# Transposes of a fused attention and feed-forward kernel: from TensorE to DMA transfers

### Which function is being tuned?

```python
xn = layernorm(x)
# attention branch: 16 heads of 32, chunks of 128 tokens, ternary weights
h = rmsnorm(xn, qkv_norm_w);  q, k, v = h @ ternary(qkv_w).T
scores = q k^T * mask            # decay mask exp(-s*(t-s')) per head, within a chunk
o = scale * (scores @ v + (q * lam_t) @ S)
S = lam_T * S + (k * lam_rev)^T v        # state carried from chunk to chunk
attn = rmsnorm(rmsnorm(o, norm_w), proj_norm_w) @ ternary(proj_w).T
# feed-forward branch, hidden width 2048
ffn = (silu(xn @ w_gate.T) * (xn @ w_up.T)) @ w_down.T
out = x + attn + ffn
```

### What was edited?

In the steady blocks KT and ZT, and in all blocks TX and TH for the next block, leave TensorE. ScalarE and VectorE now split the untransposed tile into two f16 halves side by side in SBUF (in the space of the weight staging buffer, free after the first block), and one transposing DMA per tile, issued by SyncE, writes both halves transposed. TensorE's products wait on the transfers' semaphores. The list is rearranged: k is prepared one step ahead, x and h items move (XT issues the first two x transposes after the last up product), and the norm's scaling becomes an item of its own (NZ). The transposes that prepare the very first block, and KT and ZT of block 0, stay on TensorE.

```diff
-def attention(fill, inner, head):
...
-    seq = [("Q", 0), ("K", 0), ("V", 0), ("V", 1)] + f(head)
+    seq = [("Q", 0), ("K", 0), ("V", 0), ("V", 1)] + [("KT", 0)] * (not first) + f(head)
     for s in range(STEPS):
         after, last = s == GROUPS, s + 1 == STEPS
         a, b, c, d, n = inner(s)
-        seq += [("SC", s, 0)] + f(a) + [("KT", s)] + [("NR", 0)] * after + [("ST", 0)] * last + f(b)
-        seq += [("KV", s), ("O", s, 0)] + [("XN", 0)] * last + [("SC", s, 1)]
+        seq += [("SC", s, 0)] + [("XN", 0)] * (s + 2 == STEPS) + [("TH", 0), ("TH", 1)] * last + f(a) + [("KT", s)] * first + [("NR", 0)] * after + f(b)
+        seq += [("KV", s), ("O", s, 0)] + [("NZ", 0)] * after
+        seq += [("TX", 0), ("TX", 1)] * (s + 2 == STEPS) + [("SC", s, 1)]
         if not last:
             seq += [("Q", s + 1), ("K", s + 1)]
-        seq += [("ZT", 0)] * after + f(c) + [("PJ", 0), ("ZT", 1)] * after + f(d) + [("O", s, 1)]
-        seq += [("PJ", 1)] * after
+        seq += [("ZT", 0)] * after + [("ZT", 1)] * (after and not first) + f(c) + [("KT", s + 1)] * (not first and not last)
+        seq += [("PJ", 0), ("ZT", 1)] * (after and first) + [("PJ", 0)] * (s == GROUPS + 1 and not first) + f(d)
+        seq += [("ST", 0)] * (s == GROUPS + 1) + [("O", s, 1)]
+        seq += [("PJ", 1)] * (s == GROUPS + (not first))
         if s + 1 == GROUPS:
             seq += [("V", 2), ("NA", 0), ("V", 3), ("NA", 1)]
         seq += f(n)
-    seq += [("TX", 0), ("TX", 1), ("NA", 2), *f(1), ("NA", 3), *f(1), ("NR", 1), ("TH", 0), ("TH", 1), *f(1),
-            ("ZT", 2), ("ST", 1), *f(1), ("PJ", 2), ("ZT", 3), ("XN", 1), *f(1), ("TX", 2), ("TX", 3), ("PJ", 3), *f(1),
-            ("TH", 2), ("TH", 3)]
+    seq += [("XT", 0), ("NA", 2), *f(1), ("NA", 3), *f(1), ("NR", 1), ("ST", 1), ("NZ", 1), *f(1), ("ZT", 2), ("ZT", 3)]
+    seq += [("XN", 1), *f(1), ("TX", 2), ("TX", 3), *f(1), ("TH", 2), ("TH", 3), *f(2), ("PJ", 2), ("PJ", 3)]
...
     def tensor_item(e, it, blk):
         kind = it[0]
+        if kind in ("KT", "ZT") and not isinstance(blk, int) or kind in ("TX", "TH") and not ahead(blk):
+            return
...
-            e.wait_ge(ve["TH"].sem, ve["TH"].at(blk, c + 1 - 4))
+            if isinstance(blk, int):
+                e.wait_ge(ve["TH"].sem, ve["TH"].at(-1, c + 1))
+            else:
+                e.wait_ge(moved_h[c].sem, moved_h[c].at(blk, 0))
...
-            e.wait_ge(ve["KT"].sem, ve["KT"].at(blk, s + 1))
+            if isinstance(blk, int):
+                kt = kt_0
+                e.wait_ge(ve["KT"].sem, ve["KT"].at(blk, s + 1))
+            else:
+                kt = kt_1
+                e.wait_ge(moved_k.sem, moved_k.at(blk, 16 * (s + 1)))
...
-            e.wait_ge(ve["Z"].sem, ve["Z"].at(blk, c + 1))
-            products(bank[:, :], [z[n][:, k, :] for k in range(KT) for n in range(2)],
+            if isinstance(blk, int):
+                e.wait_ge(ve["Z"].sem, ve["Z"].at(blk, c + 1))
+            else:
+                e.wait_ge(moved_z[c % 2].sem, moved_z[c % 2].at(blk, 16 * (c // 2 + 1)))
+            z = z_parts(blk, c)
+            products(bank[:, :], [z[:, KT * n + k, :] for k in range(KT) for n in range(2)],
...
-            if (kind, h) == ("G", 0):
-                e.wait_ge(ve["TX"].sem, ve["TX"].at(blk, 0))
+            if (kind, h) == ("G", 0) and isinstance(blk, int):
+                e.wait_ge(ve["TX"].sem, ve["TX"].at(-1, TPB))
+            elif (kind, h) == ("G", 0):
+                for c in range(TPB):
+                    e.wait_ge(moved_x[c].sem, moved_x[c].at(blk, 0))
...
         elif kind == "KT":
-            e.wait_ge(pe["KT"].sem, pe["KT"].at(blk, it[1] + 1))
-            e.activation(kt[0], bank_of(it, blk)[:, 0:HALF], ACT.Copy).then_inc(ac["KT"].sem, 1)
+            if isinstance(blk, int):
+                e.wait_ge(pe["KT"].sem, pe["KT"].at(blk, it[1] + 1))
+                e.activation(kt_0[0], bank_of(it, blk)[:, 0:HALF], ACT.Copy).then_inc(ac["KT"].sem, 1)
+            else:
+                e.wait_ge(ve["K"].sem, ve["K"].at(blk, it[1] + 1))
+                e.activation(k_src[:, 0:HALF], kl[:, :], ACT.Copy).then_inc(ac["KT"].sem, 1)
...
-            e.wait_ge(pe["ZT"].sem, pe["ZT"].at(blk, c + 1))
-            e.activation(z[0][:, :, :], bank_of(it, blk)[:, :].rearrange("p (k t) -> p k t", k=KT), ACT.Copy)\
-                .then_inc(ac["Z"].sem, 1)
+            if isinstance(blk, int):
+                e.wait_ge(pe["ZT"].sem, pe["ZT"].at(blk, c + 1))
+                if c == 3:
+                    e.wait_ge(*cut(len(PIECES) - 1))
+                e.activation(z_parts(blk, c)[:, 0:KT, :], bank_of(it, blk)[:, :].rearrange("p (k t) -> p k t", k=KT), ACT.Copy)\
+                    .then_inc(ac["Z"].sem, 1)
+            else:
+                e.wait_ge(ve["ZN"].sem, ve["ZN"].at(blk, c + 1))
+                e.activation(z_src[c % 2][:, 0:D], o[:, c % 2, :], ACT.Copy).then_inc(ac["Z"].sem, 1)
         elif kind in ("TX", "TH"):
             c = it[1]
-            dst, scale = (xt, X_SCALE) if kind == "TX" else (ht, 1.0)
+            scale = X_SCALE if kind == "TX" else 1.0
+            if not ahead(blk):
+                made, src, moved = ((ve["XN"], x_src, moved_x) if kind == "TX" else (ve["H"], h_src, moved_h))
+                e.wait_ge(made.sem, made.at(blk, c + 1))
+                if c >= 2:
+                    e.wait_ge(moved[c - 2].sem, moved[c - 2].at(blk, 16))
+                elif isinstance(blk, int) and (kind, c) == ("TX", 0):
+                    e.wait_ge(*cut(len(PIECES) - 2))
+                e.activation(src[c % 2][:, 0:D], x_tile(blk, c), ACT.Copy, scale=scale).then_inc(ac[kind].sem, 1)
...
-            lo(kt[1], bank_of(it, blk)[:, 0:HALF], 1.0, kt[0], ac["KT"], s + 1).then_inc(ve["KT"].sem, 1)
+            if isinstance(blk, int):
+                lo(kt_0[1], bank_of(it, blk)[:, 0:HALF], 1.0, kt_0[0], ac["KT"], s + 1).then_inc(ve["KT"].sem, 1)
+            else:
+                lo(k_src[:, HALF:2 * HALF], kl[:, :], 1.0, k_src[:, 0:HALF], ac["KT"], s + 1).then_inc(ve["KT"].sem, 1)
...
-            lo(z[1][:, :, :], bank_of(it, blk)[:, :].rearrange("p (k t) -> p k t", k=KT), 1.0, z[0][:, :, :],
-               ac["Z"], c + 1).then_inc(ve["Z"].sem, 1)
+            if isinstance(blk, int):
+                z = z_parts(blk, c)
+                lo(z[:, KT:2 * KT, :], bank_of(it, blk)[:, :].rearrange("p (k t) -> p k t", k=KT), 1.0, z[:, 0:KT, :], ac["Z"], c + 1).then_inc(ve["Z"].sem, 1)
+            else:
+                lo(z_src[c % 2][:, D:2 * D], o[:, c % 2, :], 1.0, z_src[c % 2][:, 0:D], ac["Z"], c + 1)\
+                    .then_inc(ve["Z"].sem, 1)
...
             t = x_tile(blk, c)
+            lo(x_src[c % 2][:, D:2 * D], t, X_SCALE, x_src[c % 2][:, 0:D], ac["TX"], c + 1).then_inc(ve["TX"].sem, 1)
             e.scalar_tensor_tensor(out=t, in0=t, scalar=rs[:, 1, c % 2:c % 2 + 1],
                                    in1=qn_b[:, :], op0=ALU.mult, op1=ALU.mult).then_inc(ve["H"].sem, 1)
...
+            lo(h_src[c % 2][:, D:2 * D], x_tile(blk, c), 1.0, h_src[c % 2][:, 0:D], ac["TH"], c + 1)\
+                .then_inc(ve["TH"].sem, 1)
...
-                    elif kind == "TH" and n < 2:
-                        load_x(e, blk, row, n + 2)
+                    elif kind == "TH":
+                        e.wait_ge(ve["TH"].sem, ve["TH"].at(blk, n + 1))
+                        e.sem_inc(sp_turn, 1)
+                        e.dma_start_transpose(ht_parts[:, :, P * n:P * (n + 1)], h_src[n % 2]).then_inc(moved_h[n].sem, 16)
+                        if n < 2:
+                            load_x(e, blk, row, n + 2)
+                    elif kind == "XT":
+                        e.wait_ge(pe["U"].sem, pe["U"].at(blk, HT))
+                        e.sem_inc(sp_turn, 1)
+                        for c in range(2):
+                            e.dma_start_transpose(xt_parts[:, :, P * c:P * (c + 1)], x_src[c]).then_inc(moved_x[c].sem, 16)
+                    elif kind == "TX" and n >= 2:
+                        e.wait_ge(ve["TX"].sem, ve["TX"].at(blk, n + 1))
+                        e.sem_inc(sp_turn, 1)
+                        e.dma_start_transpose(xt_parts[:, :, P * n:P * (n + 1)], x_src[n % 2]).then_inc(moved_x[n].sem, 16)
+                    elif kind == "KT" and not isinstance(blk, int):
+                        e.wait_ge(ve["KT"].sem, ve["KT"].at(blk, n + 1))
+                        e.sem_inc(sp_turn, 1)
+                        e.dma_start_transpose(kt_parts.rearrange("p (a f) -> p a f", a=4), k_src).then_inc(moved_k.sem, 16)
+                    elif kind == "ZT" and not isinstance(blk, int):
+                        e.wait_ge(ve["Z"].sem, ve["Z"].at(blk, n + 1))
+                        e.sem_inc(sp_turn, 1)
+                        e.dma_start_transpose(z_parts(blk, n), z_src[n % 2]).then_inc(moved_z[n % 2].sem, 16)
```

(76 more changed lines are left out.)

### Where does the old version spend its time?

How to read it: one execution, slowest core, us unless ns; L and a number is a source line. 1 busy time by engine, 2 the same in 40 slices (tenths; PEclk the granted TensorE clock), 3 DMA queues, 4 the chain that set the end, 5 groups by cost and what they waited for, 6 DMA issues and landing times.

```text
span 1503.8 us, 25054 instructions
## 1 busy us (share of the span) xinstructions
PE 1423.7 (95%) x9392; PEld 791.3 (53%) x9392; DVE 958.2 (64%) x1919; ACT 472.2 (31%) x890; POOL 124.0 (8%) x137
## 2 busy tenths in 40 slices
PE   4778789999999999999999999999999999999998
PEld 2345345555555555555555555555555555555554
DVE  8878677556665557556585555755566565755657
ACT  6545442322322322223222222232232322222222
POOL 5752220000000000000000000000000000000000
PEclk9989899999999999999999999999999999999999
DMA  6132201200020000200002000110002000020001
GB/s 273 56 115 83 78 22 46 71 23 19 14 96 22 22 22 25 91 24 22 22 34 73 25 18 22 62 56 22 22 18 89 27 22 19 30 86 22 22 22 43
DMA packets 72583, 70.58 MB, mean 47 GB/s; under 512 B 7968, under 2 KB 57120, under 8 KB 70816
## 3 DMA queue, kind: packets, MB, share of 16 engines
q1 hardware_dynamic: 72192, 68.97, 13.9%
q10 hardware_dynamic: 288, 0.01, 0.0%
HBM read 35.40 MB, written 8.39 MB: 29 GB/s over the span
## 4 chain that ended last, share of the span: by engine, by line
PE 72%; DVE 17%; ACT 4%; issue 4%; POOL 2%; DMA 1%; SPq 1%; DVEq 0%; ACTq 0%
PE bank L417 68%; PE bank L454 2%; DVE arena L665 1%; DVE small L1068 1%; DVE sg L721 1%; DVE arena L581 1%; DVE sm L617 1%; DVE sm_lo L581 1%; PE bank L501 1%; DVE arena L678 1%; DVE xt_lo L582 1%; ACT arena L569 1%; POOL small L737 1%; ACT stage L935 1%; DVE arena L652 1%
## 5 line engine op out<-in xcount | busy, mean ns | idle before, releaser
L417 PE MATMUL bank<-wd_hi,arena 128*128 128x512 f16 x1024 | 327.6, 383 | 7.8 <-POOL wd_lo L886 6.3
L417 PE MATMUL bank<-xt_hi,wg_hi 128*128 128x512 f16 x512 | 195.6, 382 | 2.4 <-DVE wg_lo L1092 2.3
L417 PE MATMUL bank<-xt_hi,wu_hi 128*128 128x512 f16 x512 | 194.1, 379 | 3.2 <-DVE sg L721 3.2
L417 PE MATMUL bank<-wd_lo,arena 128*128 128x512 f16 x512 | 195.9, 383 | 0.0
L417 PE MATMUL bank<-xt_lo,wg_hi 128*128 128x512 f16 x512 | 195.5, 382 | 0.0
L417 PE MATMUL bank<-xt_hi,wg_lo 128*128 128x512 f16 x512 | 195.4, 382 | 0.0
L417 PE MATMUL bank<-xt_hi,wu_lo 128*128 128x512 f16 x512 | 194.0, 379 | 0.0
L417 PE MATMUL bank<-xt_lo,wu_hi 128*128 128x512 f16 x512 | 194.0, 379 | 0.0
L721 DVE SCALAR_TENSOR_TENSOR sg<-bank,small,sg 128x512 f32<-128x512 f32 x128 | 95.9, 749 | 135.6 <-PE bank L417 135.6
L569 ACT ACTIVATE arena<-sg 128x512 f16<-128x512 f32 x128 | 80.6, 630 | 321.1 <-DVE sg L721 321.1
L678 DVE SCALAR_TENSOR_TENSOR arena<-bank,small,arena 128x512 f32<-128x512 f32 x160 | 119.8, 749 | 90.8 <-PE bank L417 84.8
(11 more groups left out here) (174 smaller groups left out, 2153.4 us busy)
## 6 DMA issues: line engine op xcount, KB each, us to landing
q_stack<-q_parts SPq DMA_DIRECT2D x192, 64.0 KB, 2.2
k_stack<-k_parts SPq DMA_DIRECT2D x192, 64.0 KB, 2.2
xin<-x SPq DMA_DIRECT2D x34, 256.0 KB, 4.5
arena<-x SPq DMA_DIRECT2D x8, 1024.0 KB, 5.4
out<-arena SPq DMA_DIRECT2D x32, 256.0 KB, 2.0
stage<-gate_t SPq DMA_DIRECT2D x4, 1024.0 KB, 5.3
stage<-up_t SPq DMA_DIRECT2D x4, 1024.0 KB, 4.7
stage<-down_t SPq DMA_DIRECT2D x4, 1024.0 KB, 4.8
```

The costliest lines, as they stand in the source:

```text
L417: last = e.matmul(dst, a, b, start=start and n == 0, stop=stop and n == len(lhs) - 1)
```

### How fast was the old version?

| | |
|---|---|
| median of 3 runs | 1504.89 us (1503.9 to 1541.01) |
| the profiled execution, its time | 1505.63 us |
| its span in the profile | 1503.8 us |
| TensorE busy | 1423.7 us (95%), 9392 matmuls |
| VectorE / ScalarE / GpSimd busy | 958.2 (64%) / 472.2 (31%) / 124.0 (8%) |
| granted TensorE clock, mean | 0.989 |
| main DMA queue | 68.97 MB, 13.9% of 16 engines |

### Faster or slower?

New time over old: 0.9648, so faster.

The changed kernel takes 1451.35 us (median; 1450.45 to 1452.19) against 1504.55 us for the kernel before; the ratio is 0.9648, 95% interval 0.9629 to 0.9667: about 53 us faster. The 1541.01 us in the table of before is one execution in a slower state, which the ratio leaves out. The profiled execution spans 1450.1 us, against 1503.8 us before.

What follows compares the result with a forecast made beforehand. TensorE was taken to set the pace in steady blocks. From 1505 us, 480 removed transposes took 53 us and stalls added 10 us, giving 1462 us, range 1444 to 1530.

Steps and rivals of the forecast that it cites:

- Eight transposes hold TensorE 0.11 us each; 64 a block are 7.0 us.: TensorE, steady blocks: removing 64 f32 transposes (32 for x and h, 16 for k, 16 for z) saves 7.0 us a block.
- The splits move from PSUM to SBUF at an unchanged sum.: ScalarE and VectorE: the f16 splits read SBUF instead of PSUM, and their summed time stays unchanged.
- I allow 1 to 2 us of stall a block, 10 us in all.: Steady block's end: the transposing transfers are mostly hidden but stall TensorE 1 to 2 us a block; 10 us added.
- the sum: Whole kernel: 1505 us before, less 53 us for 480 removed transposes, plus 10 us of stall, gives 1462 us.
- The first block loses 32 transposes, 3.5 us.: First block: only the 32 transposes of x and h leave TensorE, counted as a gain within the 53 us.
- Eight transfers at 2.0 to 4.5 us take 16 to 36 us, against about 36 us to the scores.: Block's end: eight x, z, x, h transfers precede the q and k stacks the first scores need; mostly hidden.
- If a transpose occupies the queue for 6 us, the time is about 1565 us.: Strongest way to slower: eight 256 KB transposes plus stacks overrun the slack by 16 us a block, 112 us over seven.

### Why was the prediction right, and where its terms were off?

The main cause of the result: TensorE was the engine that everything waited for in the steady blocks, and the change takes 64 transposes per block off it while the transfers that replace them land behind other work. With the transposes put back on TensorE as dummies that nothing waits for, and all else as changed, a steady block took 176.45 us, against 169.0 in the changed kernel and 177.4 before: 7.45 of the 8.4 us gained are time on TensorE. The kernel took 1502.95 us, the time of before within the interval (0.998 to 1.0001).

**"Eight transposes hold TensorE 0.11 us each; 64 a block are 7.0 us."** Right: 64 dummies lengthened a block by 7.45 us, 0.116 us each. The price is read from the step between starts (eight transposes from 1296.33 to 1297.24 us in the profile before) and not from the mean length of one (276 ns for the dummies), which overlaps the next: 64 at that price would be 18 us a block, and the dummies cost 7.45.

**"The splits move from PSUM to SBUF at an unchanged sum."** Right: VectorE 958.2 before and 953.5 us after, ScalarE 472.2 and 476.9 us.

**"I allow 1 to 2 us of stall a block, 10 us in all."** This is the term that failed in the steady blocks. The transfers caused no such stall, and waits even went: over 900 us of steady blocks TensorE's listed waits fell from 11.8 to 6.5 us. Two waits of 1.1 us a block on VectorE disappeared, one at the block's end and one in mid-block; shorter ones, of at most 0.7 us, stand in their place. With the dummies back, a block was still 0.95 us shorter than before. A steady block is 8.4 us shorter in all, 177.4 to 169.0; the sum had 7.0 less 1 to 2.

**"The first block loses 32 transposes, 3.5 us."** Wrong in sign: the first block ends 4.4 us later. There VectorE, ScalarE and GpSimd still cut the weights, and in the changed kernel TensorE's time is not what counts (32 dummies put into it cost nothing). What the sum left out is the new order: the change also moved the statistics, the normalisation and the splits of the next x and h from the block's tail into its last attention steps, among work of VectorE and ScalarE that TensorE waits for. With only that put back in the first block, the first steady block started 8.5 us earlier, which is 4.1 us earlier than in the kernel before, and the kernel took 1444.75 us. Whether VectorE's or ScalarE's moved items cost the time stays open. Together: from the first steady block to the end 58.1 us went where the sum had 39 (49 less 10 of stall), and the first block lost 4.4 where the sum had a gain of 3.5. The first error is 19 us, the second 8 us the other way, and the 11 us between them separate the forecast of 1462 us from 1451 us. That it came so near is in part luck: the two errors go against each other.

**"Eight transfers at 2.0 to 4.5 us take 16 to 36 us, against about 36 us to the scores."** Right that they are hidden, with less room than it sounds. The scores come 35.4 us after the first of the eight (1253.09 to 1288.47 us). The transposes land in 3.2 to 3.7 us, but hold the queue only 1.25 us each, so landings overlap; and for 11.7 us of the time the queue waits for z. The Trainium skill (Advanced Engine Details and Errata, "X-Bar Transpose (TRN2)") says that "TRN2 transpose DMAs are as fast as regular DMAs". In landing the trace is not far from it (3.2 to 3.7 us, against 4.6 us for a 256 KB load and, for a 256 KB store, 2.0 us before and 3.6 us beside the transposes). In rate and in time on the issuing queue it does not agree: two transposes alone moved 189 GB/s with the DMA engines busy all the time, against 330 GB/s for the queue of the kernel before (68.97 MB in 13.9% of 1503.8 us, an estimate), and one held the queue 1.25 us, against 0.35 to 0.43 us for a plain transfer of the same size.

**"If a transpose occupies the queue for 6 us, the time is about 1565 us."** It occupies the queue for 1.25 us, but the mechanism is real and near. Cutting every transpose in two, with the same bytes, doubled the time that transposes hold the queue and took the kernel to 1509.56 us, its whole gain lost: the first scores of a block then waited 4.0 to 4.95 us for their stacks, and TensorE ran at the lower clock for some microseconds after. At the block with 4.95 us the stacks went out 6.6 us later relative to the first x transpose (34.26 instead of 27.64 us after it), so an estimated 1.7 us of the delay was slack.

### What carries over to other kernels?

Price an instruction on a saturated engine by the step between starts in the timeline, and multiply by the blocks in which that engine is what others wait for; in a stage with another limit the same removal can gain nothing, and the reordering that comes with it can cost. Work that moves to a DMA queue was free here as long as its issues fitted between the queue's own deadlines: count the time that each holds the queue up to the first consumer behind it. At the sizes of this kernel, 64 to 256 KB, that time went by the number of transposes and not by their bytes, so few large ones beat many small ones.

### What did the runs show of the hardware that was not expected?

- A transposing DMA within SBUF holds the issuing queue about as long at every size of these runs: 1.25 us for 256 KB and 1.20 us for 128 KB of k in the changed kernel, 1.25 to 1.27 us for the halves of 128 KB of x and h, and 1.17 to 1.27 us for the halves of k and z (64 and 128 KB). These are medians but for the last; single ones took up to 2.7 us. A plain 256 KB transfer holds it 0.35 to 0.43 us, a 64 KB copy 0.60 us.
- Transposes move bytes at a little over half the rate of plain transfers: 189 GB/s with all 16 DMA engines busy, in the 2 us in which two of them ran alone. Over the whole kernel the queue's bytes rose by 31.5 MB and its share of 16 engines from 13.9% of 1503.8 us to 27.6% of 1450.1 us, 191 us more: about 165 GB/s for the transposes, against 330 GB/s for the rest (an estimate from these two rows, with the rest taken as unchanged).
- An idle time of 4.95 us on TensorE cost more than itself: the steps after it were twice as long until about 5 us later, at a granted clock of 0.81 and 0.84 in the two 10 us stretches around it.
